# Row hots, slot chunks and the sums of a graph layer: five edits to a one-core kernel on Trainium2

## The chip, the cores and the metric

The kernel runs on one core of one Trainium2 chip. The metric is the time of one execution on the device, in microseconds (us). Five engines work beside each other, each in the order of its own queue, and wait for each other on semaphores: PE (matrix products), DVE (vector), ACT (activations, copies), POOL (constants, gathers by index) and SP (transfers).

## What is computed

One layer of a graph network with 50000 nodes and 25000 edges of 64 features. The edges are sorted by `dst`, not by `src`. Their rows are summed twice per node, once by receiver and once by sender, a small two-layer network follows, and a layer norm of the sum with x:

```python
in_agg = jax.ops.segment_sum(edge_feat, receivers, num_segments=N_NODES)
out_agg = jax.ops.segment_sum(edge_feat, senders, num_segments=N_NODES)
upd_in = jnp.concatenate([in_agg, out_agg, node_feat], axis=1)
hcat = jax.nn.relu(upd_in @ W1 + b1)
return hcat @ W2 + b2          # then: x = layernorm(x + this)
```

W1 is 192 x 256, W2 256 x 64; all is float32. `receivers` is dst, `senders` is src.

## The kernel before

Nodes are taken in 49 pairs of two blocks of 512 nodes. Each block has three bins of nodes. For each bin and side (in: by dst, out: by src) up to 128 edge rows are fetched, and a matmul with a 0/1 matrix ("hots") of edge against node gives the sums. The edge rows of the in side are consecutive and come by plain transfers of SP. Those of the out side have to be found first, and are gathered by POOL, six gathers of 128 rows a pair. That makes two stages.

**The prelude** (0 to about 100 us) sorts the edges by src into bins. DVE works out block and bin of each edge (L528 to L539), then 0/1 matrices of edge against block (`macro_hot`, L545, 196 tiles of 98 columns). PE counts with them (L914). DVE also makes `row_hot` and `next_below` (L560, L562), from which PE picks where each bin's in rows start (L921 to L923). In the text of PE's queue these nine matmuls stand behind the counts and ahead of the lookups (L930). DVE compares mates (L567 to L572), scans the counts (L582) and compares blocks (L587, four parts). The lookups give each edge its rank, ACT copies them out of PSUM (L810), and DVE makes of them the slot of each edge (L599 to L609). In between, the row values are multiplied into `macro_hot`: tile by tile by ACT (L794, `ROWS_BY_ACT` = 140 tiles, 9 after each copy of counts, 40 at once, 5 after each copy of lookups), the other 56 by DVE at once (L593). Then the slot stage: 14 chunks of 14 tiles, each a 0/1 matrix of edge against slot (384 wide). DVE makes twelve (L619, three buffers), ACT two (L822 and L825, one buffer), the 8th and the 13th (`ORDER`); PE takes them in order of number (L947). The sum is the row of each slot (`slot_bits`, L827, `slot_row`, L634), from which POOL gathers (L481). The constant `slot_count` (0 to 383, each twice, f16) comes from POOL's iota at L467.

**The loop over pairs.** DVE's `pair_hots` waits for all rows of a pair and makes the local numbers (L665), the second and third bf16 part of each row (L666, L673) and twelve hots (L670). PE's `gather` sums with them (L973): per bin and side three parts and two blocks, each a matmul with 128 x 64 weights, whose outputs are the PSUM partitions 0 to 63 or 64 to 127 (64-column tiles, two beside each other). ACT copies the sums (L838, L839). PE's `layer1` multiplies x (L984, 64-row tiles) and the sums (L990), ACT does relu (L833), and `layer2` multiplies by W2 (L1003), with 128 x 32 weights, four beside each other on PSUM partitions 0, 32, 64, 96. DVE turns and norms (L686 to L713), ACT finishes (L852). PE's order per pair m is layer1(m), gather(m+1), layer2(m). The rows have three buffers: POOL gathers for pair m once pair m-3 has been summed, so the first 18 gathers run in a row.

## Time and profile before

| | us |
|---|---|
| median of 3 runs | 556.8 (555.7 to 557.39) |
| the profiled execution | 556.73 |
| its span in the profile | 554.9 |
| granted clock of PE, mean | 0.979 of 2.4 GHz |
| prelude, to the first gather of POOL | 101.2 |
| sums of pair 0 / pair 2 start on PE | 115.5 / 133.0 |
| PE busy in the span | 487.9 (88%) |
| DVE / ACT / POOL busy | 494.3 / 373.4 / 334.5 |

A row of the timeline gives start, length, engine, line, operation, the tiles written and read, their shapes and a count of merged instructions; in square brackets stands how long the engine had been idle and what ended that. The windows view gives the busy time of each engine in a stretch. PEclk is the granted clock of PE as a share of 2.4 GHz.

### The profile page before, as it was taken

The page shows a single profiled execution, that of the slowest core. Times are in us where ns is not written, and L with a number is a line of the kernel's source. Part 1 is how long each engine was busy: PE and PEld are TensorE (multiplying, and loading weights), DVE is VectorE, ACT ScalarE, POOL GpSimd, SP SyncE. Part 2 cuts the span into 40 slices and gives each one's busy share as a digit, 9 for nine tenths or more (in the row PEclk, how much of TensorE's full clock was granted, in tenths as well). Part 3 has the DMA queues.
Part 4 walks back from the last instruction along what each step waited for, and adds up shares of the span by engine and source line. Part 5 has one row for each costly group of instructions (what it writes and reads, how often), then busy time and mean ns, then how long its engine had stood idle before and what let it go on. Part 6 is the DMA issues. An engine that isn't in the chain of part 4 may idle for free.

```text
span 554.9 us, 16496 instructions
## 1 busy us (share of the span) xinstructions
PE 487.9 (88%) x5514; PEld 280.7 (51%) x5514; DVE 494.3 (89%) x1744; ACT 373.4 (67%) x822; POOL 334.5 (60%) x314
## 2 busy tenths in 40 slices
PE   0944686269999999999999999999999999999992
PEld 0944686145545455554555545555455554555550
DVE  7997997267999999999999999999999999999982
ACT  1699957024777676676767767677676776767665
POOL 5000000577777877777777777787777777787200
PEclk9999999779999999999999999999999999999997
DMA  2993000233656656655555555555555556555510
GB/s 58 221 261 90 2 2 1 44 55 74 146 126 156 144 134 154 144 122 142 130 147 133 135 142 129 151 124 141 140 129 147 131 133 145 125 143 135 142 57 38
DMA packets 75700, 66.20 MB, mean 119 GB/s; under 512 B 50600, under 2 KB 51624, under 8 KB 75144
## 3 DMA queue, kind: packets, MB, share of 16 engines
q1 hardware_dynamic: 59200, 43.12, 31.9%
q0 software_dynamic: 9408, 9.80, 11.2%
q10 hardware_dynamic: 7056, 12.85, 6.0%
q8 instruction: 17, 0.28, 0.2%
q14 instruction: 19, 0.16, 0.1%
HBM read 52.78 MB, written 12.95 MB: 118 GB/s over the span
## 4 chain that ended last, share of the span: by engine, by line
PE 76%; DVE 14%; issue 4%; ACT 4%; POOL 2%; DMA 0%; SPq 0%; POOLq 0%; DVEq 0%
PE ps_hid L990 29%; PE ps_hid L984 16%; PE ps_y L1003 16%; PE ps_agg L973 13%; DVE room_b L619 4%; DVE room_a L545 2%; PE ps_y L947 2%; POOL rows_t L481 2%; ACT room_b L822 1%; DVE room_b L587 1%; DVE upto L582 1%; ACT room_b L825 1%; DVE mates L572 1%; DVE mates L670 1%; DVE room_c L528 1%
## 5 line engine op out<-in xcount | busy, mean ns | idle before, releaser
L481 POOL DMA_INDIRECT rows_t<-rows_tiled_dram,slot_row x294 | 326.5, 1110 | 182.9 <-DVE slot_row L634 92.4
L833 ACT ACTIVATE room_c<-ps_hid,b 128x1024 f32<-128x1024 f32 x98 | 109.1, 1114 | 113.3 <-PE ps_hid L990 112.7
L990 PE MATMUL ps_hid<-agg,w 64*128 64x512 f32 x784 | 176.4, 589 | 0.0
L852 ACT ACTIVATE y_t<-res,shift,rstd 128x64 f32<-128x64 f32 x392 | 135.3, 434 | 0.9 <-DVE shift L713 0.9
L990 PEld LDWEIGHTS ps_hid<-agg,w 64*128 64x128 f32 x784 | 76.0, 187 | 92.3 <-issue 92.3
L670 DVE TENSOR_SCALAR mates<-node_order,local 128x176 bf16<-128x176 bf16 x588 | 113.3, 294 | 0.0
L984 PE MATMUL ps_hid<-x_T,w 64*128 64x512 f32 x392 | 97.5, 616 | 0.0
L1003 PE MATMUL ps_y<-room_c,w 128*32 128x256 f32 x1568 | 95.0, 382 | 0.2 <-ACT room_c L833 0.2
L973 PE MATMUL ps_agg<-mates,rows_t 128*64 128x168 bf16 (+1 forms) x588 | 70.0, 246 | 13.2 <-DVE mates L673 13.2
L973 PE MATMUL ps_agg<-mates 128*64 128x168 bf16 (+1 forms) x1176 | 72.9, 242 | 0.0
L1003 PEld LDWEIGHTS ps_y<-room_c,w 128*32 128x32 f32 x1568 | 45.8, 109 | 32.8 <-issue 0.8
L973 PEld LDWEIGHTS ps_agg<-mates,rows_t 128*64 128x64 bf16 x588 | 34.4, 112 | 49.8 <-issue 48.7
L973 PEld LDWEIGHTS ps_agg<-mates 128*64 128x64 bf16 x1176 | 57.1, 112 | 0.0
L697 DVE BATCH_NORM_STATS2 stats<-res 128x6 f32<-128x64 f32 x392 | 54.4, 212 | 1.7
L984 PEld LDWEIGHTS ps_hid<-x_T,w 64*128 64x128 f32 x392 | 33.9, 187 | 43.1 <-issue 43.1
L947 PE MATMUL ps_y<-room_a,room_b 128*128 128x98 f16 x588 | 32.0, 220 | 16.7 <-DVE room_b L619 13.1
L666 DVE TENSOR_TENSOR mates<-rows_t 128x768 f32<-128x768 f32 x49 | 46.6, 951 | 0.0
L673 DVE TENSOR_TENSOR mates<-mates 128x768 bf16<-128x768 f32 x49 | 46.1, 941 | 0.0
L838 ACT COPY agg<-ps_agg 128x512 f32<-128x512 f32 x49 | 28.5, 582 | 25.2 <-PE ps_agg L973 23.4
L947 PEld LDWEIGHTS ps_y<-room_a,room_b 128*128 128x128 f16 x588 | 30.8, 105 | 17.9 <-DVE room_b L619 14.1
L794 ACT ACTIVATE room_a<-room_a,row_value 128x98 f16<-128x98 f16 x140 | 38.8, 398 | 0.0
L686 DVE STREAM_TRANSPOSE turned<-ps_y 128x512 f32<-128x512 f32 x49 | 34.5, 704 | 2.2 <-PE ps_y L1003 2.2
(116 smaller groups left out, 379.6 us busy)
## 6 DMA issues: line engine op xcount, KB each, us to landing
x_T<-x_cols_dram SPq DMA_DIRECT2D x49, 256.0 KB
x_t<-x_dram SPq DMA_DIRECT2D x49, 256.0 KB
out_dram<-y_t ACTq DMA_DIRECT2D x49, 256.0 KB
rows_t<-rows_dram SPq DMA_DIRECT2D x294, 32.5 KB
room_b<-macro_flat SPq DMA_DIRECT2D x4, 1200.5 KB
rows_t<-rows_tiled_dram,slot_row POOLq DMA_INDIRECT x294
mates<-bin_flat SPq DMA_DIRECT2D x4, 392.0 KB, 6.3
w<-w_dram SPq DMA_DIRECT2D x2, 192.0 KB, 26.7
```

What stands on the lines that cost most here:

```text
L481: nc.gpsimd.indirect_dma_start(out=rows_t[m % 3][:, 0, t, :], out_offset=None, in_=rows_tiled[:, :], in_offset=bass.IndirectOffsetOnAxis(a ...
L666: nc.vector.tensor_tensor(rest[b], rows_t[i % 3][:, :, :, 0:D], upper(rows_t[i % 3][:], D), ALU.subtract).then_inc(rest_ready, 1)
L670: made = nc.vector.tensor_scalar(hot[b][:, side, t, :], node_order[:].rearrange("p n i -> p (n i)"), local[b][:, side, t:t + 1], None, ALU ...
L673: nc.vector.tensor_tensor(last_part[b], rest[b], upper(rest[b], D), ALU.subtract).then_inc(parts_ready, 1)
L697: last = nc.vector.bn_stats(stats[b][:, n, :], res[b][:, n, :])
L833: nc.scalar.activation(hid[:, c, :], ps_hid[c][:].rearrange("p a n -> p (a n)"), ACT.Relu, bias=b_1[:, c:c + 1]).then_inc(relu_done, 1)
L852: last = nc.scalar.activation(y_t[b][:, n, :], res[b][:, n, :], ACT.Identity, bias=shift[b][:, n:n + 1], scale=rstd[b][:, n:n + 1])
L947: mm = nc.tensor.matmul(ps_slots[:, j * MACROS:(j + 1) * MACROS], tile_of(hots_here, t - c * CHUNK)[:, j * P:(j + 1) * P], tile_of(macro_r ...
L973: mm = nc.tensor.matmul(nodes, part[:, side, t, :], moving, start=n == 0, stop=n == len(parts) - 1, skip_group_check=True)
L984: nc.tensor.matmul(ps_hid[c][:, a, :], w_1[feats, 2, c * P:(c + 1) * P], x_T[b][feats, :], start=True, stop=False, skip_group_check=True)
L990: mm = nc.tensor.matmul(ps_hid[c][:, a, :], w_1[feats, part, c * P:(c + 1) * P], agg[feats, part, :], start=False, stop=part == 1, skip_gr ...
L1003: mm = nc.tensor.matmul(ps_y[b][q * SLICE:(q + 1) * SLICE, f * 256:(f + 1) * 256], w_2[:, c, f * SLICE:(f + 1) * SLICE], units[:, q // 2, ...
```

## The change

Five edits go together:

1. `slot_count`: POOL's iota makes 384 f32 values (in a tile that is free until the loop), and ACT copies them to the 768 f16 values. DVE and ACT wait for that copy before the slot stage.
2. `row_hot` and `next_below` are made by DVE after L593, no longer before the mates. PE's queue is the same there.
3. Row values: ACT puts in 112 tiles rather than 140, 4 rather than 5 after each copy of lookups, DVE 84 rather than 56.
4. ACT makes the slot chunks 5 and 12 rather than 8 and 13.
5. In the loop, the sums use 32-column tiles: each matmul of 128 x 64 weights becomes two of 128 x 32, on four blocks of PSUM partitions. And pair 0 is done in parts: DVE makes the in side as soon as the in rows are there, then the out side in halves (three gathers each, a semaphore for each half); PE multiplies x, sums the in side, multiplies it, and then sums the out side in halves; ACT copies each side as it comes.

```diff
-ROWS_BY_ACT = 5 * HOT_TILES
+ROWS_BY_ACT = 4 * HOT_TILES
-NEXT = 5
+NEXT = 4
-ORDER = [c in (7, 12) for c in range(CHUNKS)]
+ORDER = [c in (4, 11) for c in range(CHUNKS)]
...
+        slot_order = turned[:].rearrange("p n d -> p (n d)")[:, 0:SLOTS]
...
@@ gpsimd @@
-            nc.gpsimd.iota(slot_count[:], [[1, SLOTS], [0, 2]], base=0, channel_multiplier=0, allow_small_or_imprecise_dtypes=True).then_inc(consts, 1)
+            nc.gpsimd.iota(slot_order, [[1, SLOTS]], base=0, channel_multiplier=0, allow_small_or_imprecise_dtypes=True).then_inc(consts, 1)
...
-                        bounds_check=E_PAD, oob_is_err=False).then_inc(out_rows_in[m % 3], 16)
+                        bounds_check=E_PAD, oob_is_err=False).then_inc(out_rows_in[m % 3] if m else out_first[t // THIRDS], 16)
@@ vector: before the mates @@
-            dve.wait_ge(consts, 12)
-            dve.wait_ge(ends_chain, 1)
-            nc.vector.tensor_scalar(next_below[:], bin_first[:], ends[:, 1, ET - 1:ET], None, ALU.is_gt).then_inc(ends_chain, 1)
-            dve.wait_ge(ends_chain, 2)
-            nc.vector.scalar_tensor_tensor(out=row_hot[:], in0=bin_first[:], scalar=ends[:, 0, 0:1], in1=next_below[:], op0=ALU.is_gt, op1=ALU.subtract).then_inc(rows_hot, 1)
@@ vector: behind macro_row (L593), ahead of the wait for looked_kept @@
+            dve.wait_ge(consts, 12)
+            dve.wait_ge(ends_chain, 1)
+            nc.vector.tensor_scalar(next_below[:], bin_first[:], ends[:, 1, ET - 1:ET], None, ALU.is_gt).then_inc(ends_chain, 1)
+            dve.wait_ge(ends_chain, 2)
+            nc.vector.scalar_tensor_tensor(out=row_hot[:], in0=bin_first[:], scalar=ends[:, 0, 0:1], in1=next_below[:], op0=ALU.is_gt, op1=ALU.subtract).then_inc(rows_hot, 1)
...
+            dve.wait_ge(slot_counts_made, 1)
...
+            def first_hots():
...
+                dve.wait_ge(in_rows_in[0], TILES * 16)
+                at, one, two = some(1, slice(0, TILES))
...
+                last_of(at).then_inc(first_in_hots, 1)
+                dve.wait_ge(out_first[0], THIRDS * 16)
+                at, one, two = some(0, slice(0, THIRDS))
...
+                last_of(at).then_inc(first_out_hots, 1)
+                dve.wait_ge(out_first[1], THIRDS * 16)
+                at, one, two = some(0, slice(THIRDS, TILES))
...
@@ scalar @@
+            act.wait_ge(consts, 10)
+            nc.scalar.copy(slot_count[:], slot_order.unsqueeze(2).to_broadcast([P, SLOTS, 2])).then_inc(slot_counts_made, 1)
...
@@ tensor @@
+            def sums(i, j, side, macros):
...
+                for n, part in enumerate(parts):
+                    for a in macros:
+                        t = a * THIRDS + j
+                        moving = hot[b][:, side, t, :].rearrange("p (n i) -> p n i", n=8)[:, :, 0:wide]
+                        for f in range(2):
+                            q = 2 * a + f
+                            nodes = ps_agg[side][q * SLICE:(q + 1) * SLICE, :].rearrange("p (n i) -> p n i", n=8)[:, :, stripes]
+                            mm = nc.tensor.matmul(nodes, part[:, side, t, f * SLICE:(f + 1) * SLICE], moving, start=n == 0, stop=n == len(parts) - 1, skip_group_check=True)
...
+            def first_pair():
...
+                pe.wait_ge(cols_in[0], 16)
+                for c in range(2):
+                    of_nodes(0, c)
+                pe.wait_ge(first_in_hots, 1)
+                for j in range(THIRDS):
+                    mm = sums(0, j, 1, range(2))
+                mm.then_inc(first_in_summed, 1)
+                pe.wait_ge(in_copied, 1)
+                for c in range(2):
+                    of_sums(c, 0)
+                pe.wait_ge(first_out_hots, 1)
+                for j in range(THIRDS):
+                    sums(0, j, 0, range(1))
+                pe.wait_ge(hots_ready, 1)
+                pe.wait_ge(parts_ready, 1)
+                for j in range(THIRDS):
+                    mm = sums(0, j, 0, range(1, 2))
+                mm.then_inc(agg_ready, 1)
+                pe.wait_ge(out_copied, 1)
+                for c in range(2):
+                    of_sums(c, 1).then_inc(hid_ready, 1)
...
-            gather(0, 0)
-            in_turn(pe, 0, LAST, steady)
+            first_pair()
+            gather(0, 1)
+            layer2(0, 0)
+            in_turn(pe, 1, LAST, steady)
```

## Rows read from the trace of the kernel before

**Rows 1.** The page of the profile, first line.

```profile
span 554.9 us, 16496 instructions
```

**Rows 2.** The windows view: us, each engine's busy time (instructions), PEclk, DMA share, GB/s.

```profile
124.00:534.00 410.00, 409.62 (x4336) 213.61 (x4334) 386.86 (x1596) 286.46 (x603) 308.57 (x278) 1.00 0.56 135
```

**Rows 3.** The timeline of PE: start us, us, engine, line, operation, tiles, shapes, count.

```profile
299.90 1.93 PE L1003 MATMUL ps_y<-room_c,w 128*32 128x256 f32 x32
...
307.11 0.27 PE L973 MATMUL ps_agg<-mates,rows_t 128*64 128x168 bf16 x2
...
307.37 0.24 PE L973 MATMUL ps_agg<-mates,rows_t 128*64 128x168 bf16 x2
...
308.28 0.24 PE L973 MATMUL ps_agg<-mates,rows_t 128*64 128x176 bf16 x2
...
308.61 0.42 PE L1003 MATMUL ps_y<-room_c,w 128*32 128x256 f32 x4
```

**Rows 4.** The timeline of PE in the lookups of the prelude.

```profile
41.66 1.28 PE L930 MATMUL ps_hid<-upto,room_b 98*128 98x12 f16 x42 [7.63 <-DVE room_b L587]
```

**Rows 5.** The timeline of POOL in the loop over pairs.

```profile
303.84 1.49 POOL L481 DMA_INDIRECT rows_t<-rows_tiled_dram,slot_row  x1 [0.30 <-issue]
```

**Rows 6.** The timeline of POOL and DVE in the first nine us.

```profile
2.48 0.43 POOL L462 IOTA bin_first<- 128x294 f32 x1
...
3.17 4.30 POOL L467 IOTA slot_count<- 128x768 f16 x1
...
3.92 3.95 DVE L528 TENSOR_SCALAR room_c<-src_i 128x588 int32<-128x588 int32 x1 [0.66 <-DMA src_i<-src_tiles_dram]
...
7.79 0.44 DVE L529 TENSOR_SCALAR room_c<-src_i 128x392 int32<-128x392 int32 x1
```

**Rows 7.** The timeline of DVE, PE and ACT around ranks and lookups.

```profile
22.78 0.53 DVE L562 SCALAR_TENSOR_TENSOR row_hot<-bin_first,ends,next_below 128x294 f32<-128x294 f32 x1
...
29.95 0.95 PE L921 MATMUL ps_agg<-ends,row_hot 128*98 128x196 f32 x2
...
33.56 0.47 PE L923 MATMUL ps_y<-row_length,next_below 128*98 128x1 f32 x2
...
46.72 3.01 DVE L593 TENSOR_TENSOR room_a<-room_a,row 128x5488 f16<-128x5488 f16 x1
...
50.03 0.74 ACT L810 CAST picked<-ps_hid 128x504 f16<-128x504 f32 x1
...
51.98 0.51 ACT L810 CAST picked<-ps_agg 128x336 f16<-128x336 f32 x1
...
52.52 1.38 DVE L599 TENSOR_TENSOR picked<-picked,code_hot 128x2352 f16<-128x2352 f16 x1 [2.79 <-ACT picked L810]
```

**Rows 8.** The timeline of DVE, ACT and PE in the slot stage.

```profile
56.49 34.51 DVE L619 TENSOR_TENSOR room_b<-slot_count,slot 128x5376 f16<-128x5376 f16 x12
...
80.80 8.23 ACT L822 ACTIVATE room_b<-slot_count,slot_acts 128x384 f16<-128x384 f16 x14 [6.05 <-PE ps_y L947]
...
88.19 2.12 PE L947 MATMUL ps_y<-room_a,room_b 128*128 128x98 f16 x42 [0.76 <-DVE room_b L619]
...
93.89 5.53 PE L947 MATMUL ps_y<-room_a,room_b 128*128 128x98 f16 x84 [3.58 <-ACT room_b L825]
```

**Rows 9.** The timeline of DVE and PE in the first three pairs.

```profile
119.42 0.17 DVE L665 TENSOR_TENSOR local<-rows_t,base 128x12 f32<-128x12 int32 x1 [3.38 <-DMA rows_t<-rows_tiled_dram,slot_row]
...
123.79 0.27 PE L973 MATMUL ps_agg<-mates,rows_t 128*64 128x168 bf16 x2
...
128.74 0.17 DVE L665 TENSOR_TENSOR local<-rows_t,base 128x12 f32<-128x12 int32 x1 [5.18 <-issue]
...
132.95 0.27 PE L973 MATMUL ps_agg<-mates,rows_t 128*64 128x168 bf16 x2 [0.38 <-DVE mates L673]
```

**Rows 10.** The windows view of PE's granted clock after two idle stretches.

```profile
93.85:97.90 4.05, 4.00 (x57) 4.01 (x58) 0.00 (x0) 0.00 (x0) 0.00 (x0) 0.61 0.02 4
...
115.50:118.30 2.80, 2.78 (x37) 2.55 (x37) 0.55 (x1) 0.00 (x0) 2.19 (x3) 0.50 0.13 17
```

More of the change, by code:

```diff
@@ L274, in gnn_kernel @@
         out_rows_in = [sem(f"out_rows_in{b}") for b in range(3)]
+        out_first = [sem(f"out_first{a}") for a in range(2)]
+        first_chain = sem("first_chain")
+        first_in_hots = sem("first_in_hots")
+        first_in_summed = sem("first_in_summed")
+        first_out_hots = sem("first_out_hots")
         in_rows_in = [sem(f"in_rows_in{b}") for b in range(3)]
@@ L957, in _ @@
             pe.wait_ge(weights_in, 5 * 16)
+            def sums(i, j, side, macros):
+                b = i % 2
+                stripes = slice(j * BIN_STRIPES, STRIPES if j == THIRDS - 1 else (j + 1) * BIN_STRIPES)
+                wide = stripes.stop - stripes.start
+                parts = (upper(rows_t[i % 3][:], D), upper(rest[b], D), last_part[b])
+                for n, part in enumerate(parts):
[6 more added lines that the diff above has]
+                            mm = nc.tensor.matmul(nodes, part[:, side, t, f * SLICE:(f + 1) * SLICE], moving, start=n == 0, stop=n == len(parts) - 1, skip_group_check=True)
+                return mm
@@ L959, in gather @@
             def gather(k, i):
-                m, b = k * SIX + i, i % 2
+                m = k * SIX + i
                 pe.wait_ge(hots_ready, m + 1)
                 pe.wait_ge(parts_ready, m + 1)
-                parts = (upper(rows_t[i % 3][:], D), upper(rest[b], D), last_part[b])
                 for j in range(THIRDS):
-                    stripes = slice(j * BIN_STRIPES, STRIPES if j == THIRDS - 1 else (j + 1) * BIN_STRIPES)
-                    wide = stripes.stop - stripes.start
                     for side in range(2):
-                        for n, part in enumerate(parts):
-                            for a in range(2):
-                                t = a * THIRDS + j
-                                nodes = ps_agg[side][a * D:(a + 1) * D, :].rearrange("p (n i) -> p n i", n=8)[:, :, stripes]
-                                moving = hot[b][:, side, t, :].rearrange("p (n i) -> p n i", n=8)[:, :, 0:wide]
-                                mm = nc.tensor.matmul(nodes, part[:, side, t, :], moving, start=n == 0, stop=n == len(parts) - 1, skip_group_check=True)
+                        mm = sums(i, j, side, range(2))
@@ L974, in gather, with of_nodes, of_sums @@
                 mm.then_inc(agg_ready, 1)
             halves = [slice(a * D, (a + 1) * D) for a in range(2)]
+            def of_nodes(b, c):
+                for a, feats in enumerate(halves):
+                    nc.tensor.matmul(ps_hid[c][:, a, :], w_1[feats, 2, c * P:(c + 1) * P], x_T[b][feats, :], start=True, stop=False, skip_group_check=True)
+            def of_sums(c, part):
+                for a, feats in enumerate(halves):
+                    mm = nc.tensor.matmul(ps_hid[c][:, a, :], w_1[feats, part, c * P:(c + 1) * P], agg[feats, part, :], start=False, stop=part == 1, skip_group_check=True)
+                return mm
@@ L982, in layer1 @@
                 for c in range(2):
-                    for a, feats in enumerate(halves):
-                        nc.tensor.matmul(ps_hid[c][:, a, :], w_1[feats, 2, c * P:(c + 1) * P], x_T[b][feats, :], start=True, stop=False, skip_group_check=True)
+                    of_nodes(b, c)
                 for c in range(2):
@@ L988, in layer1 @@
                             pe.wait_ge(out_copied if part else in_copied, m + 1)
[L989 to L990 removed]
+                        mm = of_sums(c, part)
                     mm.then_inc(hid_ready, 1)
+            def first_pair():
[20 more added lines that the diff above has]
+                    of_sums(c, 1).then_inc(hid_ready, 1)
             def layer2(k, i):
```

39 lines of the change are left out of this document (34 added, 5 removed).

## The prediction

> **What bounds the kernel now.** I read the page first, for the span: 554.9 us [rows 1], with 1.83 us around it in the profiled execution of 556.73 us. That execution lies 0.07 us under the median of 556.8, so the sum is made against 556.73 and needs no correction. Then the windows view of the loop over pairs: in the 410 us from 124 to 534, PE was busy 409.62 [rows 2]. Nothing else is near it per pair: the timeline of PE shows the same instruction at 299.90 and 308.61 [rows 3], so one pair takes 8.71 us, and 410 us hold 47.1 pairs. DVE was busy 386.86 / 47.1 = 8.22 us of each, POOL 308.57 / 47.1 = 6.56 us plus an issue gap of 0.30 before each of its six gathers [rows 2, 5], 8.4 us in all. So PE sets the pace, but DVE and POOL follow at 0.3 to 0.5 us. The third view is the timeline of the first 135 us. There DVE, PE and ACT hand work to each other, and each part is read for what comes last.
>
> **Part 1: sums in 32-column blocks (every pair).** A pair's sums are 36 matmuls of 128 x 64 weights. The reader is to see their rhythm: from 307.37 to 308.28 lie four groups of six, 0.228 us each [rows 3]. That is 76 ns for two, which run side by side. 176 columns at 2.4 GHz are 73 ns, so the streaming of columns is what they wait for. The change makes them 72 matmuls of 128 x 32, four side by side on the four column blocks: 18 groups of four in place of 18 groups of two, 1.37 us both times. Whether four run side by side can be seen at L1003, which has 32-column blocks already: four matmuls that take 0.40 each fit into 0.42 us [rows 3], so they start some 6 ns apart, far below 76 / 4 = 19 ns. The gain is at the seam. The last group of six starts at 308.28 and would give way at 308.51, but L1003 starts at 308.61 [rows 3]: PE waits 0.10 us while it goes from 64-column to 32-column tiles. After the seam from L990 the first group of six takes 0.26 (307.11 to 307.37) rather than 0.228 [rows 3], so the first group behind a seam loses 0.03 more; for L1003 I take 0.02. With both stages in 32-column tiles this seam goes, 0.12 us a pair. Bounds: 0 (the seam is owed to the change from bf16 to f32, and stays) and 0.13. I take 0.12, since the same kind of loss shows at L990's seam. The period becomes 8.59 us. What is late next is DVE at 8.22 of work plus its semaphore gaps (my estimate 0.2) and POOL at 8.4, both still under it. From the third pair's sums on there are 47 seams: **-5.6 us**.
>
> **Part 2: the slot numbers made by POOL and ACT.** POOL's iota over 768 f16 values takes 4.30 us, from 3.17 to 7.47. DVE's first work on the sources starts at 3.92, takes 3.95 for 588 values and ends 0.4 after that iota. The next one, on 392 values, takes 0.44 [rows 6]. At that rate 588 values need 0.65. So DVE was held up for 3.3 us by an engine of whose result it needs nothing. The new iota has 384 f32 values. One over 294 took 0.43 [rows 6], so 0.56, and it ends at 3.73, ahead of DVE. Bounds of the gain: 0 and 3.3; I take 3.2, as POOL's small later constants now fall beside that work. Everything behind it (DVE, its transfers, PE, ACT) moves with it. ACT's copy of 768 values lies where ACT has nothing to do until the first counts, some 10 us later, and costs nothing. In the slot stage the wait for it is long satisfied.
>
> **Part 3: the first-edge hots moved on DVE.** They are two instructions, one of 0.53 [rows 7] and one a little shorter, 0.9 us on DVE, and what follows starts that much earlier: 4.1 us with part 2. But PE's queue has not been changed. On PE the matmuls on these hots (L921 to L923) stand ahead of the lookups (L930), and PE works in order. Before, they ran from 29.95 to 34.03 [rows 7], in a pause. Now the step is moved past four comparisons and the product, and PE with all its lookups waits for it. The product starts at 46.72 - 4.1 = 42.6. It covers 84 tiles rather than 56, so 3.01 x 84 / 56 = 4.5 us [rows 7], and ends at 47.1; the hots end at 48.0. Then PE: 4.1 us for L921 to L923, so 52.1, and 1.3 for the first bank of 42 lookups [rows 4], 53.4. ACT copies a bank and puts row values into some tiles between copies. With five tiles between them the copies came 1.95 apart, 0.74 of it the copy [rows 7], so 0.24 a tile and 1.7 us with four. This ACT cadence is slower than PE's 1.3. The fifth copy starts at 53.5 + 4 x 1.7 = 60.3 and ends at 60.8. Before, DVE went on at 52.52 after 2.79 us of idle time [rows 7]. Now it goes on at 60.8 and stands idle for nearly 13: **+8.3 us** net of the 4.1 won. Bounds 7.5 and 9. A cost of zero is excluded, as no lookup can pass the waiting matmuls.
>
> **Part 4: fewer row tiles by ACT, its slot chunks fifth and twelfth.** Before, the slot stage ran from DVE's first chunk at 56.49 to the end of PE's at 93.89 + 5.53 = 99.4, 42.9 us. DVE's twelve chunks take 34.51 of it. The rest is ACT: its second chunk started at 80.80 and was what PE waited 3.58 us for, and then PE still had 84 matmuls at a fallen clock [rows 8]: granted 0.61 in that stretch [rows 10], 5.53 us where two chunks at full rate take about 4. Now DVE starts at 60.8 + 3.97 = 64.8 and its last chunk is ready at 99.3. ACT has about 2.7 us of row tiles left at 60.8, so it starts with the slots at 64.8, and at 13.1 us a chunk (80.80 to 93.89) gives the fifth at 77.9. PE reaches that at about 78.4, frees the buffer at 80.4, and ACT gives the twelfth at 93.5, when PE is due to need it at 95.6. So DVE is the last, and PE's end is 99.3 + 0.1 + 2.12 [rows 8] = 101.5. The stage lasts 36.7 us, 6.2 less. Sum of parts 2 to 4: PE's slots end **2.1 us later** than before (101.5 against 99.4). The small work on first edges behind DVE's last chunk (three comparisons of 196 values, a sum over 588, three tiny ones; at 1.1 ns a value, as in [rows 6], and 0.15 an instruction some 2.4 us, my estimate) ends at about 101.7 and is hidden by PE's last chunk and ACT's copy; without that cover it would cost 2.4.
>
> **Part 5: pair 0 in parts.** It shortens the way from pair 0's last gather to its first layer, by some 3 us on DVE and 1 on PE. But the third pair's sums waited for something else: DVE got its rows at 128.74 after 5.18 us idle, and PE started at 132.95 after waiting for DVE [rows 9]. That comes from POOL's first 18 gathers in a row, which move as a block by +2.1. So this part gains nothing, and may cost: PE now has done with pair 0 early, then waits some 6 us for pair 1, whose rows came at 119.42 [rows 9], now 121.5, ready at 125.6. After 3.6 us of idle time PE's clock was at 0.61, after 12.8 at 0.50 for 2.8 us [rows 10]. So I take half rate for its next 3.2 us (the 2.8 seen, and some beyond), 1.6 us lost. PE then is at the third pair at 125.6 + 8.6 + 1.6 = 135.8, DVE at 128.74 + 2.1 + 4.2 = 135.0. The later counts: 135.8 against 132.95, **+2.8 us** (rounded down), that is 2.1 from the prelude and 0.7 from the clock (bounds 0 and 1.5).
>
> **The sum.** 556.73 + 2.8 - 5.6 = 553.9 us, 0.5% under the median.
>
> **A rule weighed.** The lookups come every 27 ns (42 in 1.28 us, less the 0.18 of the last) [rows 4], and the four matmuls of L1003 6 ns apart [rows 3]. The Trainium skill, "TensorE: Matmul & The Clock Gate", section "Wait — 56ns, not 53.3ns?", says that two matmuls never start less than about 25 ns apart, which would speak against doubling their number. The first rhythm agrees with it, the second does not, and for tiles on different column blocks the trace decides. By the rule 72 matmuls would be an estimated 1.8 us a pair, not 1.37.
>
> **The rivals.**
> - **The blocks are bound by issue (slower).** If the 72 matmuls with 72 loads come at the lookups' pace of 26.8 ns, a pair's sums take 1.93 us rather than 1.37. Less the seam that is 0.44 us a pair more than before, 20.7 in all, and 26.3 more than I forecast: 580.2 us. For it: nothing in the trace has more than 64 short loads and matmuls in a row on four blocks. Against it: L1003's starts. It decides from 19 ns a matmul on. Chance 0.11. (The 25 ns of the Trainium skill's page above would make this rival's time 1.8 us a pair.)
> - **The seam stays.** The blocks neither gain nor lose: 553.9 + 5.6 = 559.5 us, slower than before. Chance 0.10.
> - **DVE was not held up by the iota.** Then 3.2 us are missing: 557.1. For it: other iotas beside DVE's work did not slow it visibly. Chance 0.12.
> - **DVE or POOL takes over the pace.** With only 0.13 us between them and 8.59, a little more contention holds the period at 8.66: 47 x 0.07 = 3.3 us less gain, 557.2. Chance 0.10.
> - **The change does what it seems meant to, lookups included:** the move costs nothing, DVE goes on at 48.4, and 12.4 us are gained more: 541.5. PE's order speaks against it. Chance 0.05.
>
> **How the numbers follow.** The forecast has 0.52, with 551.9 to 556.0 as its own range (from the clock, ACT's cadence and the start). The range for 8 in 10 leaves out the first and the last rival (0.16) and reaches from 551.5 to 559.7. About 0.3%, 1.7 us, is what a measurement can tell from no change: faster is below 555.1, slower above 558.5. Faster: 0.9 of the forecast's 0.52 and the last rival's 0.05, 0.52. Same: the rest of the forecast and the two rivals at 557, 0.27. Slower: 0.21.
>
> **What would show it.** In the new profile: DVE's first work on the sources takes under 1 us; PE has no lookup before 51; DVE waits over 10 us for ACT's copies; PE's slots end near 101.5 with no long wait for ACT; the period between two pairs is 8.59 us, and the first L1003 group follows the sums within 0.08 us; the granted clock falls between pair 0 and pair 1. A period above 8.71 makes the forecast wrong at once, as 0.05 us there is 2.4 us of the whole.

## The result, and the profile after

Before 557.43 us (median of 20 runs, 555.62 to 561.55), after 553.86 us (20 runs, 551.84 to 562.3). The ratio is 0.9948 with a 95% interval of 0.9929 to 0.9967: the change gains 0.5%. Ratios, here and below, leave out executions over 1.5% above the fastest of their kernel (here the three over 560); medians take in all. The forecast was 553.9. The times of the changed kernel fall into groups: eleven from 551.84 to 553.86, six from 556.46 to 557.8, three from 560.51 to 562.3. The profiled execution, 557.5 us with a span of 555.7, is of the second group. So it stands 0.8 us above the profiled execution of before while the median stands 3.6 below. Two things not in the forecast lie behind that; both are found below.

First DVE's and POOL's start, against [rows 6]. The columns of each timeline are those of the rows of before.

```profile
3.87 0.47 DVE L535 TENSOR_SCALAR room_c<-src_i 128x588 int32<-128x588 int32 x1 [0.61 <-DMA src_i<-src_tiles_dram]
...
3.17 0.46 POOL L474 IOTA turned<- 128x384 f32 x1
```

DVE's first work takes 0.47 us instead of 3.95. Then DVE between blocks and ranks, against [rows 7]:

```profile
45.28 1.85 DVE L587 TENSOR_SCALAR room_b<-room_b,part 98x6272 f16<-98x6272 f16 x1 [4.39 <-DMA room_b<-macro_flat]
47.05 4.44 DVE L593 TENSOR_TENSOR room_a<-room_a,row 128x8232 f16<-128x8232 f16 x1
51.40 0.37 DVE L600 TENSOR_SCALAR next_below<-bin_first,ends 128x294 f32<-128x294 f32 x1
51.81 0.52 DVE L602 SCALAR_TENSOR_TENSOR row_hot<-bin_first,ends,next_below 128x294 f32<-128x294 f32 x1
64.86 1.38 DVE L606 TENSOR_TENSOR picked<-picked,code_hot 128x2352 f16<-128x2352 f16 x1 [12.53 <-ACT picked L860]
```

The last line is the forecast wait of "nearly 13". The first was not forecast: before the fourth of its comparisons DVE waits 4.39 us for a transfer, the fourth quarter of the block numbers. PE in the same stretch, against [rows 4]: its queue holds the lookups (L984) behind the nine matmuls on the row hots (L975 to L977).

```profile
52.38 0.97 PE L975 MATMUL ps_agg<-ends,row_hot 128*98 128x196 f32 x2 [25.82 <-DVE row_hot L602]
...
56.02 0.47 PE L977 MATMUL ps_y<-row_length,next_below 128*98 128x1 f32 x2
56.35 4.64 PE L984 MATMUL ps_hid<-upto,room_b 98*128 98x12 f16 x168
```

The slot stage, DVE, ACT and PE, against [rows 8]:

```profile
68.83 34.50 DVE L627 TENSOR_TENSOR room_b<-slot_count,slot 128x5376 f16<-128x5376 f16 x12
...
84.54 8.24 ACT L873 ACTIVATE room_b<-slot_count,slot_acts 128x384 f16<-128x384 f16 x14 [2.58 <-PE ps_y L1001]
...
97.65 7.96 PE L1001 MATMUL ps_y<-room_a,room_b 128*128 128x98 f16 x168 [0.75 <-DVE room_b L627]
```

From 68.83 to 105.61 it lasts 36.8 us, before 42.9, and once its first chunk is there PE never waits over 0.8 us. Then the first pairs on PE, against [rows 9], and the clock over pair 1's sums, against [rows 10] (windows view):

```profile
129.63 0.34 PE L1026 MATMUL ps_agg<-mates,rows_t 128*32 128x168 bf16 x4 [3.97 <-DVE mates L681]
...
132.22 2.29 PE L1096 MATMUL ps_y<-room_c,w 128*32 128x256 f32 x32
134.44 1.99 PE L1042 MATMUL ps_hid<-x_T,w 64*128 64x512 f32 x8
136.26 3.60 PE L1046 MATMUL ps_hid<-agg,w 64*128 64x512 f32 x16
139.79 0.26 PE L1026 MATMUL ps_agg<-mates,rows_t 128*32 128x168 bf16 x4
```

```profile
129.63:133.00 3.37, 3.37 (x80) 3.01 (x84) 0.00 (x0) 0.49 (x2) 2.73 (x3) 0.50 0.26 45
```

After the idle 3.97 us PE works at a granted clock of 0.50, which is 1.2 GHz, and the pair takes 10.16 us instead of 8.6. Last the seam in the loop, PE's timeline, against [rows 3]:

```profile
303.16 0.27 PE L1026 MATMUL ps_agg<-mates,rows_t 128*32 128x168 bf16 x4
...
303.38 0.27 PE L1026 MATMUL ps_agg<-mates,rows_t 128*32 128x168 bf16 x4
...
304.30 0.27 PE L1026 MATMUL ps_agg<-mates,rows_t 128*32 128x176 bf16 x4
...
304.52 1.92 PE L1096 MATMUL ps_y<-room_c,w 128*32 128x256 f32 x32
306.37 1.99 PE L1042 MATMUL ps_hid<-x_T,w 64*128 64x512 f32 x8
```

The last groups take 304.52 - 304.30 = 0.22 us, and L1096 follows without a gap, where there were 0.10. The first group takes 0.22 here instead of 0.26. The 72 matmuls last 1.36 us. Over all pairs between 200 and 500 us, the median from the first sum to the first L1096 (before: L1003) is 1.38 us instead of 1.49, and from there to the next x layer 1.83 instead of 1.86.

**Where the time went.** The third pair's sums start at 139.79 (before 132.95), 6.84 later. From pair 2's L1096 at 149.74 to pair 47's at 535.84 lie 45 periods of 8.580 us (before 8.708); 46 of them give back 5.9, the rest 0.1. 6.84 - 5.9 - 0.1 = 0.8, the difference of the spans. Without the 4.39 the execution would have taken 553.1, by this estimate.

### The profile page after: what moved, and what is told of

It reads as the page before. It is cut to its first block, busy times and chain, and to the rows that moved or that the text cites. A ratio compares the mean times of both kernels' runs of the same rounds, so it can differ in the third digit from the quotient of the medians.

```text
span 555.7 us, 20004 instructions
## 1 busy us (share of the span) xinstructions
PE 484.1 (87%) x7278; PEld 278.2 (50%) x7278; DVE 491.7 (88%) x1750; ACT 364.1 (66%) x795; POOL 333.5 (60%) x314
## 4 chain that ended last, share of the span: by engine, by line
PE 69%; DVE 12%; DMA 7%; issue 4%; POOL 3%; ACT 2%; SPq 1%; POOLq 0%; DVEq 0%
PE ps_hid L1046 27%; PE ps_hid L1042 15%; PE ps_y L1096 14%; PE ps_agg L1026 12%; DMA room_b<-macro_flat 6%; DVE room_b L627 5%; POOL rows_t L488 3%; DVE mates L678 1%; PE ps_y L1001 1%; DVE room_a L593 1%; ACT room_a L844 1%; DMA rows_t<-rows_tiled_dram,slot_row 1%; DVE stats L745 1%; DVE mates L681 1%; ACT picked L860 1%
## 5 line engine op out<-in xcount | busy, mean ns | idle before, releaser
L1046 PE MATMUL ps_hid<-agg,w 64*128 64x512 f32 x784 | 178.6, 595 | 1.4 <-ACT agg L922 0.7
L884 ACT ACTIVATE room_c<-ps_hid,b 128x1024 f32<-128x1024 f32 x98 | 106.9, 1114 | 51.5 <-PE ps_hid L1046 38.8
L1096 PE MATMUL ps_y<-room_c,w 128*32 128x256 f32 x1568 | 93.9, 380 | 0.2 <-ACT room_c L884 0.2
L1026 PE MATMUL ps_agg<-mates,rows_t 128*32 128x168 bf16 (+1 forms) x1176 | 70.8, 245 | 7.3 <-DVE mates L681 4.4
L1026 PE MATMUL ps_agg<-mates 128*32 128x168 bf16 (+1 forms) x2352 | 74.9, 243 | 0.0
L895 ACT ACTIVATE std<-var_d,eps 128x8 f32<-128x8 f32 x49 | 14.7, 301 | 72.9 <-DVE var_d L754 72.9
L1096 PEld LDWEIGHTS ps_y<-room_c,w 128*32 128x32 f32 x1568 | 46.5, 111 | 28.3 <-issue 1.2
L1026 PEld LDWEIGHTS ps_agg<-mates,rows_t 128*32 128x32 bf16 x1176 | 33.5, 98 | 46.9 <-issue 35.6
L1026 PEld LDWEIGHTS ps_agg<-mates 128*32 128x32 bf16 x2352 | 56.9, 99 | 0.0
L1001 PE MATMUL ps_y<-room_a,room_b 128*128 128x98 f16 x588 | 29.8, 213 | 14.1 <-DVE room_b L627 14.1
L742 DVE TENSOR_TENSOR res<-turned,x_t 128x512 f32<-128x512 f32 x49 | 33.9, 692 | 2.2
L734 DVE STREAM_TRANSPOSE turned<-ps_y 128x512 f32<-128x512 f32 x49 | 34.5, 703 | 1.0 <-PE ps_y L1096 1.0
```

The source lines that it names most:

```text
L884: nc.scalar.activation(hid[:, c, :], ps_hid[c][:].rearrange("p a n -> p (a n)"), ACT.Relu, bias=b_1[:, c:c + 1]).then_inc(relu_done, 1)
L1001: mm = nc.tensor.matmul(ps_slots[:, j * MACROS:(j + 1) * MACROS], tile_of(hots_here, t - c * CHUNK)[:, j * P:(j + 1) * P], tile_of(macro_r ...
L1026: mm = nc.tensor.matmul(nodes, part[:, side, t, f * SLICE:(f + 1) * SLICE], moving, start=n == 0, stop=n == len(parts) - 1, skip_group_che ...
L1046: mm = nc.tensor.matmul(ps_hid[c][:, a, :], w_1[feats, part, c * P:(c + 1) * P], agg[feats, part, :], start=False, stop=part == 1, skip_gr ...
L1096: mm = nc.tensor.matmul(ps_y[b][q * SLICE:(q + 1) * SLICE, f * 256:(f + 1) * 256], w_2[:, c, f * SLICE:(f + 1) * SLICE], units[:, q // 2, ...
```

## The experiments

Times are medians; "before" was run beside each group, at 557.52, 557.64 and 557.18 us, so the three groups can be compared. Ratios are to before.

### The changed kernel once more

No edit.

> The changed kernel once more, as the measure for the others. In its first profile DVE waited 4.39 us for the last quarter of a broadcast transfer (room_b), which the forecast did not have. Theory: that wait is the chance of a run, its times lie in two groups some 4 us apart, near 553 without the wait and near 557 with it. Rival: the wait is always there, and all runs lie together near 557 or, if something else gave it back, near 554. In the profile: the period of two pairs 8.56 to 8.59 us.

556.14 us (12 runs), ratio 0.9966 (0.9948 to 0.9983). In its profile the fourth quarter made DVE wait 0.53 us, and the lookups' wait was 12.51. By the expectation an execution with so short a wait would have come near 553; it took 556.07, so the wait alone does not sort the executions. Its pairs came less evenly. The groups view of the stretch from 200 to 530 us, of DVE and of POOL (busy, mean ns, idle time ahead and its causes), first of the changed kernel's first profile:

```profile
L673 DVE TENSOR_TENSOR local<-rows_t,base 128x12 f32<-128x12 int32 x39 | 6.8, 176 | 5.1 <-issue 3.4 <-DMA rows_t<-rows_tiled_dram,slot_row 1.3
...
L488 POOL DMA_INDIRECT rows_t<-rows_tiled_dram,slot_row x229 | 256.2, 1119 | 69.8 <-issue 69.2 <-PE ps_agg L1026 0.6
```

and of this run:

```profile
L673 DVE TENSOR_TENSOR local<-rows_t,base 128x12 f32<-128x12 int32 x38 | 6.6, 174 | 9.0 <-DMA rows_t<-rows_tiled_dram,slot_row 7.3 <-issue 0.7
...
L488 POOL DMA_INDIRECT rows_t<-rows_tiled_dram,slot_row x226 | 258.6, 1144 | 68.9 <-issue 67.0 <-PE ps_agg L1026 1.8
```

DVE waits 7.3 us for gathered rows, and POOL's six gathers with their gaps (67.0 / 226 = 0.30) take 6 x (1.144 + 0.30) = 8.66 us, over PE's 8.56. The mean period is 8.631, and 45 x (8.631 - 8.564) = 3.0 us of the gain are given back; 8.564 is the period in profiles where all pairs are even. So in stretches POOL seems to set the pace: a rival of the forecast, partly come true.

### Row hots ahead of the mates again

```diff
+            (L600 to L602: next_below, row_hot)
             dve.wait_ge(mates_in, QUADS * 16)
...
-            (L600 to L602, behind L593)
```

> The first-edge hots are made ahead of the mates again, all else as in the changed kernel. Theory (PE's lookups wait behind the nine matmuls that wait for these hots): PE's first lookup comes near 38 to 40 us rather than 56, DVE's wait for ACT's copies falls from 12.5 us to under 2, and the whole gains some 11 to 12 us: 542, or 545 where the last quarter of the transfer lands late. Rival (the lookups are late for the transfer or for ACT's copies, and the move cost nothing): the same time as the changed kernel within 1 us, or 0.9 us slower, as DVE has the two instructions on its path again.

544.36 us, ratio 0.9768 (0.9747 to 0.9789), 11.8 less than the changed kernel beside it. DVE's timeline shows the wait gone:

```profile
42.86 1.85 DVE L593 TENSOR_SCALAR room_b<-room_b,part 98x6272 f16<-98x6272 f16 x1 [1.36 <-DMA room_b<-macro_flat]
...
49.55 1.38 DVE L606 TENSOR_TENSOR picked<-picked,code_hot 128x2352 f16<-128x2352 f16 x1 [0.48 <-ACT picked L860]
```

Moving two instructions of 0.9 us cost 11.8. This is the largest effect of any part, and it points against the change.

### Sums in 64-column tiles again, and the 32-column ones alone

```diff
-                        for f in range(2):
-                            q = 2 * a + f
-                            nodes = ps_agg[side][q * SLICE:(q + 1) * SLICE, :]...
-                            mm = nc.tensor.matmul(nodes, part[:, side, t, f * SLICE:(f + 1) * SLICE], moving, ...)
+                        for f in range(1):
+                            nodes = ps_agg[side][a * D:(a + 1) * D, :]...
+                            mm = nc.tensor.matmul(nodes, part[:, side, t, :], moving, ...)
```

> The sums in 64-column tiles again, all else as in the changed kernel. Theory (a seam between 64-column and 32-column tiles costs PE 0.12 to 0.15 us a pair, nothing else in the block form matters): the period goes from 8.56 back to 8.71 us and the time up by 47 x 0.13 to 0.15, 6 to 7 us, to near 560. Rival (the period fell for another reason, such as DVE or POOL being less in the way in the new order): the period stays at 8.56 to 8.6 and the time within 1 us.

560.27 us, ratio 1.0059 (1.0038 to 1.0079), 4.1 above the changed kernel beside it, with a mean period of 8.708. Expected were 6 to 7; part of the difference is that the repeat's own pairs were uneven. The seam is back: the last group starts at 303.71 and takes 0.23, and L1095 starts 0.10 later. This version holds all edits but the 32-column sums, and stands 560.27 - 557.52 = 2.75 us above the kernel before: that is what the others cost together.

```profile
303.71 0.24 PE L1025 MATMUL ps_agg<-mates,rows_t 128*64 128x176 bf16 x2
...
304.04 1.93 PE L1095 MATMUL ps_y<-room_c,w 128*32 128x256 f32 x32
```

The opposite edit puts the 32-column sums alone into the kernel before.

> The kernel before with one edit, its sums in 32-column tiles. Theory (the seam): each pair where PE sets the pace takes 8.56 rather than 8.71 us, 47 x 0.15 = 6.9 us, less what POOL's pace gives back, 0 to 4: 550.5 to 554.5. Rival (the block form helps only together with the other edits): no gain.

551.92 us, ratio 0.9905 (0.9872 to 0.9938), 5.7 under before, with a mean period of 8.564. Its prelude is that of the kernel before, instruction for instruction, yet DVE waited for the fourth quarter. DVE's timeline of the kernel before, and of this one:

```profile
39.69 7.12 DVE L587 TENSOR_SCALAR room_b<-room_b,part 98x6272 f16<-98x6272 f16 x4
```

```profile
48.44 1.85 DVE L587 TENSOR_SCALAR room_b<-room_b,part 98x6272 f16<-98x6272 f16 x1 [3.41 <-DMA room_b<-macro_flat]
```

So that transfer's landing is a matter of chance, in the kernel before too. The version holds only one of the five edits and is still not slower than all of them: its ratio lies below that of the repeat (0.9966, 0.9948 to 0.9983) and overlaps with that of the first measurement (0.9948, 0.9929 to 0.9967). The change of data type at the seam is still there, and the gap is gone. So the tile width makes the seam, and it is worth 8.708 - 8.564 = 0.144 us a pair; what is given back in uneven stretches comes off that.

### Pair 0 as the others

PE's `first_pair`, DVE's `first_hots`, the halves of the gathers and ACT's separate copies are undone.

```diff
-            first_hots()
+            pair_hots(0, 0)
...
-            first_pair()
-            gather(0, 1)
-            layer2(0, 0)
-            in_turn(pe, 1, LAST, steady)
+            gather(0, 0)
+            in_turn(pe, 0, LAST, steady)
```

> Pair 0 in one piece again (hots, sums, copies and layer 1 in the order of the kernel before), all else as in the changed kernel. Theory (the third pair's sums are bound by POOL's 18 gathers, and PE in parts falls to half its clock while it waits for pair 1): 1.5 to 2 us faster than the changed kernel, as PE is warm at pair 1; the third pair's sums start 26.1 + 4.3 us behind POOL's first gather. Rival (pair 0 in parts brings the first results earlier, and this carries on): 1 to 3 us slower.

553.52 us, ratio 0.9945 (0.992 to 0.997); the changed kernel beside it 0.9966 (0.9948 to 0.9983), not told apart. Its profiled execution took 558.2. The sums of pairs 1 and 2 start 127.86 - 104.15 = 23.71 and 136.42 - 104.15 = 32.27 us behind POOL's first gather, in the changed kernel 125.86 - 103.63 = 22.23 and 32.46. The parts win 1.5 us at pair 1 and have lost it at pair 2. The gain of 1.5 to 2 us expected here was wrong in this profile, as pair 0 itself then meets the low clock:

```profile
118.00:121.00 3.00, 2.56 (x72) 2.52 (x72) 0.97 (x3) 0.00 (x0) 2.39 (x3) 0.50 0.15 22
121.00:124.00 3.00, 3.00 (x16) 1.29 (x10) 1.65 (x6) 1.07 (x2) 2.38 (x3) 0.52 0.21 36
```

### Five gathers by POOL, the sixth by SP

```diff
-                for t in range(TILES):
+                for t in range(TILES if m == 0 else TILES - 1):
                     nc.gpsimd.indirect_dma_start(
...
+                sp.dma_start(rows_t[b][:, 0, TILES - 1, :], rows_tiled[0:P, :]).then_inc(in_rows_in[b], 16)
```

> In the changed kernel, from the second pair on, POOL makes five of the six gathers and the sixth is a plain transfer by SP of 128 fixed rows (so the out sums of the last bin are not the reference's). Theory (in the loop the pace is PE's 8.56 us a pair, but in stretches POOL's, whose six gathers with what DVE takes from it come to 8.5 to 8.7 us): with POOL at some 7.2 us no pair is longer than 8.6 between pair 2 and pair 47, PE has no gap there, and the time is 2 to 4 us below the changed kernel's: 551 to 553. Rival (the longer pairs come from DVE's own work or from transfers): pairs of 8.7 to 9.0 us stay, and the time within 1 us.

551.72 us, ratio 0.9872 (0.9836 to 0.9907), 4.4 under the changed kernel. All periods of its profile are even (mean 8.564), and POOL is far from the bound: the window of 200 to 530 us has it busy for 216 us, not 258.

```profile
200.00:530.00 330.00, 330.00 (x4887) 171.74 (x4884) 317.40 (x1318) 237.01 (x502) 216.06 (x184) 1.00 0.57 138
```

Not all of the 4.4 us is the loop's pace. With fewer gathers ahead of them, pair 2's sums start at 135.96, 29.95 us behind POOL's first gather at 106.01, and in the repeat of the changed kernel 32.46: 2.5 us come from there, which leaves some 2 for the pace. The uneven profiles lose 3.0 to 4.8 over even ones. Since kernels with six gathers also had even profiles (8.564 to 8.580 in six of them), the one profile proves little. That POOL makes the uneven stretches is argued from its busy time and its 8.66 us above; this run doesn't show it.

### The old iota

```diff
-            nc.gpsimd.iota(slot_order, [[1, SLOTS]], ...)
+            nc.gpsimd.iota(slot_count[:], [[1, SLOTS], [0, 2]], ...)
...
-            nc.scalar.copy(slot_count[:], slot_order.unsqueeze(2).to_broadcast([P, SLOTS, 2])).then_inc(slot_counts_made, 1)
```

> In the changed kernel the slot numbers come from POOL's 768-wide iota again, with no copy by ACT. Theory (that iota holds DVE's first work on the sources up): that work takes 3.9 us again rather than 0.5, all of the prelude comes 3.4 to 3.6 us later, and the time rises by as much, less what the transfer's wait covers. Rival (DVE was held up by something else at the start): the work stays at 0.5 us and the time within 1 us.

558.59 us, ratio 1.002 (0.999 to 1.0049), against 0.9966 of the changed kernel: 2 to 3 us longer. DVE's and POOL's timelines show the cause return:

```profile
4.18 3.69 DVE L535 TENSOR_SCALAR room_c<-src_i 128x588 int32<-128x588 int32 x1 [0.92 <-DMA src_i<-src_tiles_dram]
...
3.17 4.30 POOL L474 IOTA slot_count<- 128x768 f16 x1
```

### Work for PE while it waits

Eight idle matmuls of 128 x 512 on PE behind pair 0's first layer.

```diff
+                for c in range(8):
+                    nc.tensor.matmul(ps_y[1][:], ident[:], w_1[:, 0:2, :].rearrange("p k h -> p (k h)"), start=True, stop=True, skip_group_check=True)
```

> In the changed kernel PE does eight idle matmuls (their result is not used) between the end of pair 0's first layer and pair 1's sums. Theory (after 4 to 5 us of idle time PE runs pair 1 at half its clock, which costs 1.6 us up to the third pair's sums): the granted clock stays at 1.0 there, the third pair's sums start 8.6 rather than 10.2 us behind the second's, and the time falls by up to 1.6 us, less what POOL's pace takes back. Rival (the time is set by POOL's gathers in any case): the third pair's sums start earlier, the time stays.

569.96 us, over 556.96 to 582.22; the expected gain did not come. The two lowest of the ten, 556.96 and 559.89, are no faster than before either (ratio 1.0009, 0.9979 to 1.0038). One part of the expectation came true: PE's timeline has pair 1 at full clock, in 136.61 - 128.04 = 8.57 us, not 10.23 (125.86 to 136.09) as in the changed kernel beside it.

```profile
120.98 7.13 PE L1086 MATMUL ps_y<-w,ident 128*128 128x512 f32 x16
128.04 0.26 PE L1026 MATMUL ps_agg<-mates,rows_t 128*32 128x168 bf16 x4
...
136.61 0.26 PE L1026 MATMUL ps_agg<-mates,rows_t 128*32 128x168 bf16 x4
```

But the eight last 7.13 us where 3.5 were idle, and in two pairs of the profiled execution (566.53), both at a turn of the loop, PE stops for 4.17 and 3.84 us, and the granted clock is 0.50 for 3.4 us behind each. These pairs take 14.8 and 15.3 us. No other execution of this version was profiled. The first stop:

```profile
229.70 3.60 PE L1042 MATMUL ps_hid<-x_T,w 64*128 64x512 f32 x8 [4.17 <-issue]
```

### The old share of ACT

```diff
-ROWS_BY_ACT = 4 * HOT_TILES
+ROWS_BY_ACT = 5 * HOT_TILES
-NEXT = 4
+NEXT = 5
-ORDER = [c in (4, 11) for c in range(CHUNKS)]
+ORDER = [c in (7, 12) for c in range(CHUNKS)]
```

> The changed kernel with part 4 undone: ACT puts in 140 row tiles again (5 after each copy of lookups), DVE 56, and ACT makes the slot chunks 8 and 13. Nothing is left out. Theory: the order of ACT's chunks shortened the slot stage, because ACT can only begin its second chunk once PE has taken its first, and takes 13.1 us for it; with the old order PE waits for the 13th and then has two chunks left. In the kernel before the stage lasted 42.9 us from DVE's first chunk; here DVE starts it 1.4 us earlier than in the changed kernel (56 tiles in the product rather than 84), so PE's slots end at about 63.5 + 42.9 = 106.4 rather than 101.8, and the whole is 4.6 us longer than the changed kernel on the same chip, about 560.7. PE shows a wait of 3 to 4 us for ACT's chunk near the end. Rival: ACT's chunks were never the last, its idle 12 us while the lookups are held up take the extra tiles, and the time falls by the 1.4 us, to 554.7.

561.01 us, ratio 1.007 (1.004 to 1.01), 4.9 above the repeat of the changed kernel (556.14). The profiled execution is the slowest of the five, 567.16; DVE's twelve chunks take the same 34.50 in it. The slot stage in DVE's and PE's timelines:

```profile
68.61 34.50 DVE L627 TENSOR_TENSOR room_b<-slot_count,slot 128x5376 f16<-128x5376 f16 x12
...
106.03 5.54 PE L1001 MATMUL ps_y<-room_a,room_b 128*128 128x98 f16 x84 [3.60 <-ACT room_b L876]
```

It lasts 43.0 us, with the wait for ACT of before and the 5.5 us of the last two chunks [rows 8]. (DVE waited 4.80 us for the fourth quarter in this profile.) The theory holds (it gave 560.7), and the rival, 554.7, falls.

### The fourth quarter ahead of the weights

```diff
+            sp.wait_ge(macros_in[QUADS - 1], 16)
             for half in range(2):
                 sp.dma_start(w_1[half * D:(half + 1) * D], ...)
```

> The changed kernel, in which SP waits for the last quarter of the block numbers to have landed before it issues the loads of the weights and what stands behind them. Nothing is left out. Theory: the fourth quarter lands late in some executions (DVE waited 4.39, 0.53, 1.36, 3.41 and 3.07 us for it in five profiles) because the weights, rows and columns that SP issues behind it share the DMA engines; alone, it lands as soon as the third, DVE's wait for it is under 0.5 us in the profile, and the times of the executions lie closer together: none above 556, median 552 to 553.5. Rival: the late landing belongs to the quarter itself (a broadcast of one row to 98 partitions), the waits stay between 0 and 4.4 and the median stays that of the changed kernel, 553.9 to 556.1.

555.88 us (552.06 to 557.4), ratio 0.9968 (0.9951 to 0.9986). In its one profile the four comparisons run without a wait:

```profile
35.24 7.11 DVE L588 TENSOR_SCALAR room_b<-room_b,part 98x6272 f16<-98x6272 f16 x4
```

By the last semaphore event of the transfer the quarter landed at 39.42, the earliest of all profiles, and SP issued the first load of the weights at 39.44 (in the changed kernel at 12.68, with the quarter still on its way). But that profile is of the fastest execution (552.06), and two profiles of other versions with the early constants had no wait either (landings at 39.60 and 40.39), so it doesn't show that the order of the transfers decides. The expected median of 552 to 553.5 did not come: five executions lie between 552.06 and 553.66, seven between 555.72 and 557.4. If the edit removes the wait in every execution, which one profile can't show, the landing doesn't make the two groups. Uneven pairs are the likelier cause, since they move the time by 3 to 5 us, but no profile of a slower execution of this version was taken.

### The product between the third and the fourth comparison

The version with the row hots back, and L593 moved.

```diff
             for q in range(QUADS):
...
+                if q == QUADS - 1:
+                    (the product of L593)
                 dve.wait_ge(macros_in[q], 16)
```

> The changed kernel with the row hots made ahead of the mates again, and the product of DVE's row tiles put between its third and fourth comparison of blocks. Nothing is left out. Theory: as the version with the row hots back (544.4) gains 11.8 us and still waited 1.36 us in its profile for the fourth quarter, the product of 4.4 us covers that wait in every execution; DVE goes on with the ranks when ACT has copied the lookups. The lookups of the fourth quarter then come 4.4 us later than the product allowed before, so DVE waits for their copies: with the fourth comparison ending at 49.0 and PE and ACT needing some 3.5 us behind it, the ranks start at 52.5 rather than 49.6. Then the time is 544.4 + 2.9 - 1.4 = 545.9. Rival: the executions with a wait of over 3 us are as frequent there as elsewhere, so covering it is worth more than the 2.9, and the median is 543 or lower.

544.27 us, ratio 0.9795 (0.9771 to 0.9819): not told apart from the version without the move (0.9768, 0.9747 to 0.9789). Expected were 545.9, or by the rival 543 or lower; it is neither. The wait for the transfer is gone, and a wait for the lookups' copies has come instead:

```profile
41.42 4.43 DVE L596 TENSOR_TENSOR room_a<-room_a,row 128x8232 f16<-128x8232 f16 x1
45.77 1.84 DVE L600 TENSOR_SCALAR room_b<-room_b,part 98x6272 f16<-98x6272 f16 x1
51.22 1.38 DVE L605 TENSOR_TENSOR picked<-picked,code_hot 128x2352 f16<-128x2352 f16 x1 [3.61 <-ACT picked L859]
```

### Four idle matmuls

The version above with four of the idle matmuls.

> The version before with four idle matmuls of 128 x 512 on PE behind pair 0's first layer. Nothing of the computation is left out, and work is added. Theory: with eight of them, pair 1's sums, second and first layer took 8.57 us at full clock (128.04 to 136.61), without them 10.23 (125.86 to 136.09), but the eight lasted 7.13 us and so pushed pair 1's sums back by 2.2 to 3. Four last 3.6 us, which is the idle stretch of 3.46, so pair 1's sums start when their hots are ready, at full clock, and the third pair's sums 1.6 us earlier, if DVE has its hots by then: 0.8 to 1.6 us less than the version without them. Rival one: the clock falls before pair 0's sums anyway, the four run at half rate, 7 us, and the time is 2 us more. Rival two: the changed code ahead of the loop brings back the stops of 4 to 6 us at the turns of the loop seen with eight: one or two pairs of over 12 us, and 6 to 12 us more.

543.96 us (542.21 to 544.77), ratio 0.9768 (0.9754 to 0.9782), the lowest median of all, but not told apart from the version without them (544.27) or the one with the row hots back (544.36). The expected 0.8 to 1.6 us are not seen in the medians. On PE:

```profile
111.36 3.70 PE L1085 MATMUL ps_y<-w,ident 128*128 128x512 f32 x8
116.20 0.26 PE L1025 MATMUL ps_agg<-mates,rows_t 128*32 128x168 bf16 x4 [1.13 <-DVE mates L680]
...
124.76 0.26 PE L1025 MATMUL ps_agg<-mates,rows_t 128*32 128x168 bf16 x4
```

POOL's first gather was at 93.95, so the third pair's sums start 30.81 us behind it. In the version without them it was 127.03 - 93.78 = 33.25: 2.44 earlier now, and pair 1 takes 8.56 us instead of 127.03 - 115.81 = 11.22. No stop at the turns of the loop came with four.

## Why the prediction was right, and where it was not

- **Part 1, 32-column blocks: right in kind, undersized.** The seam is worth 0.144 us a pair, not 0.12: L1003's stage gave back 0.03 rather than the 0.02 I took, and the first group of the sums, which I had left as it was, 0.015. The period of an undisturbed pair is 8.56, not 8.59. In stretches the pairs are uneven (mean period 8.63 to 8.67), and of 6.8 us up to 5 are given back. That the term of -5.6 still fits is two errors against each other: -5.9 in the profile, -4.1 and -5.7 in the two comparisons. The 8.4 us for POOL were too low: the window held 278 gathers, 46.3 pairs' worth and not 47.1, so six of them with their gaps make 6 x (308.57 / 278 + 0.30) = 8.46, and 8.5 at the 1.119 us of the profile after.
- **Part 2, the iota: right.** DVE won 3.48 us at its start. The whole shows 2 to 3.
- **Part 3, the row hots: right, both the mechanism and its size.** Idle 12.53 against "nearly 13"; undone, 11.8 us come back. The last rival gave 541.5 for a kernel without the hold-up; it measured 544.36. In its profile 1.36 us are the wait for the transfer and 45 x (8.636 - 8.59) = 2.1 the uneven pairs.
- **The step that was missing** stands between parts 2 and 3. I moved DVE's fourth comparison ahead with the rest, as if its data were there. The one trace of before shows no wait, and its semaphore events show why: the quarter landed at 43.44, and DVE came to it at 44.96, so the slack was 1.5 us. The landing moves by more than that. In the changed kernel's two profiles it came at 45.25 and 41.47, in the other versions with the early constants between 39.42 and 45.44, and with the old iota at 47.22 and 48.42, though SP issued the transfer there within 0.15 us of the time in the kernel before (15.50). The prelude of before hides part of that: its ranks start at 52.52 after 2.79 us idle [rows 7], and with the 3.41 they started at 54.17, 1.65 later. The sum leaves it out; in the first profile of the changed kernel it cost all its 4.39 us, as every step behind stands that much later: POOL's first gather is at 107.42, and at 103.63 in the repeat, which waited 3.86 less.
- **Part 4, ACT's chunks: right.** 36.8 us against 36.7, PE's slots end at 105.61 - 4.39 = 101.2 against 101.5; undone, 4.9 us are lost.
- **Part 5, pair 0 in parts: right in the sum.** The way from POOL's first gather to the third pair's sums grew from 132.95 - 101.24 = 31.71 to 32.37 us, 0.66 against 0.7. The clock's price is 10.23 - 8.57 = 1.66 (forecast 1.6). Not foreseen: pair 0 as a whole meets a low clock of its own, of varying length (2.8 us in [rows 10], some 5.5 here), so undoing the part gains nothing certain. Nor is the price fixed: pair 1 took from 9.8 to 11.2 us in the profiles of the versions with 32-column sums that met the low clock there, 1.2 to 2.7 above 8.57.
- **The rivals.** Issue-bound blocks (580.2) and "the seam stays" fell at once; 72 matmuls in 1.36 us are 18.9 ns apiece. The rule of the Trainium skill's "TensorE: Matmul & The Clock Gate", section "Wait — 56ns, not 53.3ns?", 25 ns start to start, would have made it 1.8 (an estimate by that page); on four column blocks the trace does not agree. "The iota is not the cause" fell by the old iota's 3.69 us. "DVE or POOL takes over the pace" came true in part of the executions: uneven pairs stand in the profiles of the repeat (556.07 us) and of pair 0 as a whole (558.2), around its 557.2. That POOL makes them is argued, not shown.

So the time was met, but not by every step. The two terms taken by themselves hold: the kernel with all edits but the 32-column sums stands 2.75 us above before (forecast +2.8), the one with these sums alone 5.7 below (forecast -5.6). The waits for the transfer (0 to 4.4 us) and the uneven pairs (0 to 4.8) were missing in the sum, and a period taken 0.03 us too long (1.2 us in all) stood against them. That the median came within 0.1 us is luck: it lies at the upper end of the lowest group of executions, and the repeat of the same kernel gave 556.14.

## What to carry to other kernels

When an engine's work is moved ahead, ask of each of its inputs when it lands and by how much that scatters; that nobody waited for it in one trace says nothing of its slack; compare the landing with the start of its reader (here 43.44 and 44.96). Read the queue of the consumer too, for two instructions of 0.9 us moved behind PE's place for them cost 11.8. Where the second engine follows the first by 0.1 us in a period, count on its spread, not on its mean, for what a gain there will leave.

## What the runs showed of the hardware

- **A switch of tile width costs even with nothing else changed.** Between 64-column and 32-column tiles PE lost 0.144 us a pair. The Trainium skill's "TensorEngine Tiling (Array Packing)", section "Key Properties", says that a change of tiling mode drains TensorE. The traces agree: 0.10 us from the last group to L1095 (303.71 + 0.23 to 304.04, above) with the switch, none without.
- **POOL and DVE.** In the kernel before L528 ended at 3.92 + 3.95 = 7.87, 0.40 behind the end of POOL's iota, 3.17 + 4.30 = 7.47 [rows 6]; without that iota the same instruction takes 0.47. The Trainium skill's "SBUF — State Buffer", section "SBUF: two separate sides", says of the port pair that the two share: a POOL instruction, or a DVE instruction in a two-port performance mode, whichever starts first, has it for its whole length, and the other is blocked. The rows agree with this, as the iota was first in both; that L528 ran in such a mode no run here shows. With the iota back in the changed kernel the DVE instruction again ended at 4.18 + 3.69 = 7.87.
- **POOL's gathers are longer beside DVE's transpose.** In the changed kernel's first profile 42 of 229 lasted about 1.5 us instead of 1.0, 37 of them with their longest overlap on DVE's L734. Whether the same lock does it is open. POOL's timeline:

```profile
301.10 1.00 POOL L488 DMA_INDIRECT rows_t<-rows_tiled_dram,slot_row  x1 [0.30 <-issue]
302.40 1.50 POOL L488 DMA_INDIRECT rows_t<-rows_tiled_dram,slot_row  x1 [0.30 <-issue]
```

- **The same program has two paces.** With six gathers the loop's mean period was 8.56 to 8.58 in six profiles and 8.63 to 8.67 in four, with a mean gather of 1.12 and 1.14 to 1.15 us. Which comes is open.
- **Stops at the turn of a loop.** With eight instructions more ahead of PE's loop, PE stood still for 4.17 and 3.84 us at two turns, and the queue that brings instructions moved 39 packets rather than 21 (both from the page's third part, the one with the eight matmuls first). With four it did not. The cause is open; that instructions were fetched anew there is argued from the packets alone.

```profile
q8 instruction: 39, 0.64, 0.5%
```

```profile
q8 instruction: 21, 0.34, 0.3%
```
